# Two-layer decoder: the hidden keys of two attentions zeroed after the exponential, the normed input turned one period earlier

### Which function is being tuned?

```python
# both self attentions: 16 heads of 16 features; x is layer-normed first, the result is added to x
# layer 0 ("l0a"): biases, rotary embedding, causal mask
dots = einsum('bnih,bnjh->bnij', rope(q) * scale, rope(k))
attn = softmax(where(i < j, -100000.0, dots))
# layer 1 ("l1a"): causal mask with a window of 64 keys
weights = softmax(einsum('bhsd,bhtd->bhst', q, k) * 0.25 + where((j <= i) & (j > i - 64), 0, -inf))
# layer 1 to the context ("l1x"): RMS norm of q and k, then rotary embedding by position, no mask
attn = softmax(einsum('bhnd,bhmd->bhnm', rope(rms_norm(q)), rope(rms_norm(k))) / 4)
```

### Which lines change?

The pipeline has one stage more. The normed input of a sequence is formed at the beginning of VectorE's next period, and TensorE turns it behind the weighted values of that period instead of near the end; ScalarE copies it ahead of the maxima, and copies the turned attention output right behind the first exponential. In l1x the turned input uses another PSUM bank. VectorE takes the last of its four maxima behind the rotated q and k of l1x. The second mask matmul of l0a and l1a is gone: the exponentials are taken of unmasked scores, and the probabilities of hidden keys are then set to zero, in l0a by an affine_select of GpSimd (one per bank), in l1a by a minimum with a table of 0 and 2 on VectorE. The expert weights, which GpSimd halves into a high and a low part, are done in two chunks, one behind l0a's loop and one behind l0x's. Branches that no call takes are left out of the diff.

```diff
-    SC, PV = 3, 4
+    XN, PR, QK, SC, PV = 1, 2, 3, 4, 5
...
+        by_position = mask is not None and keep is None
...
-        xn_tp = turn_bank[:, 0:D]
+        xn_tp = (vm_bank if late else turn_bank)[:, 0:D]
...
             def scores_turned(b, par):
-                for g in range(HG):
-                    pe.wait_ge(max_done, 4 * b + g + 1)
-                    if mask is not None:
-                        pe.matmul(score_banks[g][:], mask[:],
-                                  k.ident_bf[:, None, :].broadcast_to([P, 4, S]), start=True, stop=True,
-                                  skip_group_check=True)
+                pe.wait_ge(max_done, 4 * b + 4)
...
             def weighted_values(b, vbuf):
-                pe.wait_ge(exp_done, 4 * b + 4)
+                pe.wait_ge(exp_done if mask is None else zeroed, 4 * b + 4)
                 pe.wait_ge(v_done, b + 1)
                 waits(pe, x_done, b)
...
             def body(t, phase, live):
-                par, other, sc = phase % 2, (phase - 1) % 2, (phase - SC) % 2
                 if live(SC):
-                    scores(t - SC, sc)
+                    scores(t - SC, (phase - SC) % 2)
                 if live(PV):
-                    weighted_values(t - PV, phase % 4)
-                if live(1):
-                    project_qk(t - 1, other)
+                    weighted_values(t - PV, (phase - PV) % 4)
+                if live(XN):
+                    turn_x(t - XN, (phase - XN) % 2)
+                if live(PR):
+                    project_qk(t - PR, (phase - PR) % 2)
                 if live(PV):
                     turn_o(t - PV)
-                if live(2) and late:
-                    turn_qk(t - 2)
+                if live(QK) and late:
+                    turn_qk(t - QK)
                 if live(SC):
                     turn_max(t - SC)
-                    scores_turned(t - SC, sc)
+                    scores_turned(t - SC, (phase - SC) % 2)
                     add_max(t - SC)
-                if live(0):
-                    turn_x(t, par)
                 if live(PV):
                     turn_o_n(t - PV)
-                if live(1):
-                    project_v(t - 1, other)
+                if live(PR):
+                    project_v(t - PR, (phase - PR) % 2)
                 if live(PV):
                     project_out(t - PV)
-                if live(1) and rotated and not late:
-                    turn_qk(t - 1)
+                if live(PR) and rotated and not late:
+                    turn_qk(t - PR)
...
+            def zero_hidden(b, g):
+                dve.wait_ge(exp_done, 4 * b + g + 1)
+                dve.tensor_tensor(probs_t[:, g, :, :], probs_t[:, g, :, :],
+                                  keep[:, None, :].broadcast_to([P, 4, S]), ALU.min
+                                  ).then_inc(zeroed, 1)
...
             def body(t, phase, live):
+                if live(XN):
+                    b = t - XN
+                    dve.wait_ge(norm.rstd_done, b + 1)
+                    waits(dve, xn_tp_done, b - 1)
+                    dve.tensor_scalar(xn[:, xp, :], seq(x, b), norm.mean_var[:, xp, 0:1],
+                                      norm.rstd[:, xp, :], ALU.subtract, ALU.mult
+                                      ).then_inc(xn_done, 1)
                 if live(0):
...
+                    waits(dve, xn_done, t - 1)
                     norm_statistics(dve, norm, k, x, t, par)
                 if live(SC):
...
+                    for g in range(HG - 1):
+                        head_max(t - SC, g)
+                if live(QK) and late:
...
+                if live(SC):
+                    head_max(t - SC, HG - 1)
+                    max_parts(t - SC)
...
+                if live(SC) and keep is not None:
+                    zero_hidden(t - SC, 0)
+                    zero_hidden(t - SC, 1)
                 if live(PV):
...
                     dve.tensor_tensor(seq(x, b), out_p, seq(x, b), ALU.add).then_inc(x_done, 1)
+                if live(SC) and keep is not None:
+                    zero_hidden(t - SC, 2)
+                    zero_hidden(t - SC, 3)
...
             def body(t, phase, live):
...
                     act.activation(o_wide[:], o_bank[:], ACT.Copy).then_inc(o_wide_done, 1)
+                if live(XN):
+                    b = t - XN
+                    act.wait_ge(xn_tp_done, b + 1)
+                    waits(act, v_p_done, b - 1)
+                    act.activation(xn_t[:, xp, :, :].rearrange("p c t -> p (c t)"), xn_tp,
+                                   ACT.Copy).then_inc(xn_t_done, 1)
...
                     exps(t - SC, 0)
-                if live(0):
-                    act.wait_ge(xn_tp_done, t + 1)
-                    waits(act, v_p_done, t - 1)
-                    act.activation(xn_t[:, par, :, :].rearrange("p c t -> p (c t)"), xn_tp,
-                                   ACT.Copy).then_inc(xn_t_done, 1)
-                if live(SC):
-                    exps(t - SC, 1)
                 if live(PV):
...
                     act.activation(o_t[:].rearrange("p c t -> p (c t)"), o_tp,
                                    ACT.Copy).then_inc(o_t_done, 1)
                 if live(SC):
-                    exps(t - SC, 2)
-                    exps(t - SC, 3)
+                    for g in range(1, HG):
+                        exps(t - SC, g)
...
             def body(t, phase, live):
+                if live(SC) and by_position:
+                    b = t - SC
+                    for g in range(HG):
+                        pool.wait_ge(exp_done, 4 * b + g + 1)
+                        pool.tensor_tensor(arrived[:, g:g + 1], k.eps[:, 0:1], k.eps[:, 0:1], ALU.add)
+                        pool.affine_select(probs_t[:, g, :, :], probs_t[:, g, :, :], [[0, 4], [1, S]],
+                                           ALU.is_ge, 0.0, base=0, channel_multiplier=-1
+                                           ).then_inc(zeroed, 1)
...
+            def halve(pool, n, chunks):
+                pool.wait_ge(loaded[n][0], 16)
+                for c in chunks:
+                    pool.tensor_copy(high[n][:, c, :], weights[n][:, c, :]).then_inc(halved[n], 1)
+                    pool.wait_ge(halved[n], 2 * c + 1)
+                    pool.tensor_tensor(low[n][:, c, :], weights[n][:, c, :],
+                                       high[n][:, c, :].bitcast(F32), ALU.subtract
+                                       ).then_inc(halved[n], 1)
...
+                            pool_after=lambda pool: halve(pool, "L0_experts", [0]))
...
+            heads_attention(nc, "l1a", x, k, w["L1_attn_w_in"], w["L1_attn_w_out"], mask=window, keep=table["keep"],
+                            scale=HD ** -0.5, loads=[loaded["L1_attn_w_in"], loaded["L1_attn_w_out"]])
...
+        np.where((key.T > q.T) | (key.T <= q.T - 64), 0.0, 2.0)], 1).astype(np.float32)}
```

More of the change, by code:

```diff
@@ L179, in heads_attention @@
         o_t = sb("o_t", [P, KC, S])
+        if by_position:
+            arrived = sb("arrived", [P, HG])
+        if mask_by_dve:
+            masked = sb("masked", [P, HG, 4, S], BF16)
         score_banks = [bank(f"scores{i}") for i in range(HG)]
@@ L226, in turn_x @@
                 pe.wait_ge(xn_done, b + 1)
-                if rotated:
+                if late:
+                    waits(pe, v_done, b - 1)
+                    waits(pe, max_t_done, b - 3)
+                elif rotated:
                     waits(pe, qk_t_done, b - 1)
@@ L245, in project_qk @@
                         for c in range(KC):
-                            last = pe.matmul(qk_bank[:], left[:, par, c, :], right[:, c, 0:2 * D],
+                            last = pe.matmul(qk_bank[:, 0:width], left[:, par, c, :],
+                                             right[:, c, 0:width],
                                              start=n == c == 0, stop=n == 2 and c == KC - 1)
+                    if ctx_t is not None:
+                        pe.wait_ge(c_high_done, b + 1)
+                        for n, (left, right) in enumerate(((c_high, w_high), (c_high, w_low),
+                                                           (c_low, w_high))):
+                            if n == 2:
+                                pe.wait_ge(c_low_done, b + 1)
+                            for c in range(KC):
+                                last = pe.matmul(qk_bank[:, D:2 * D], left[:, par, c, :],
+                                                 right[:, c, D:2 * D],
+                                                 start=n == c == 0, stop=n == 2 and c == KC - 1)
                 elif rotated:
@@ L279, in turn_qk @@
                 pe.wait_ge(rot_done, b + 1)
-                if not late:
+                if late:
+                    waits(pe, qk_t_done, b)
+                else:
                     pe.wait_ge(xn_t_done, upto(b + 2))
@@ L298, in scores @@
                                          start=j == 0, stop=True, skip_group_check=True)
```

(105 more changed lines are left out.)

122 lines of the change are left out of this document (52 added, 70 removed).

### What did one profiled run look like?

One profiled execution on the slowest core, in us unless ns is written; L12 is line 12 of the kernel. 1 busy time (PEld: TensorE's weight loads), 2 busy tenths in 40 slices (PEclk: granted clock), 3 DMA queues, 4 the chain that ended last, 5 costly groups with the idle time before them and its releaser, 6 DMA issues. The chain is left out here.

```text
span 1711.5 us, 45661 instructions
## 1 busy us (share of the span) xinstructions
PE 1464.5 (86%) x16654; PEld 1100.0 (64%) x16654; DVE 1127.2 (66%) x2829; ACT 674.2 (39%) x1590; POOL 534.1 (31%) x652
## 2 busy tenths in 40 slices
PE   2899999997998999997999999985999999822866
PEld 1677777765996777775777777754777777611323
DVE  4777777763776888885444444434776777757987
ACT  0344444432332111111444444432555555533844
POOL 2333323350111111110000000006888888714007
PEclk9999999998999999998999999997999999975987
DMA  7000000000110000000000000000000000010002
GB/s 261 2 2 0 0 0 0 0 2 16 34 31 19 1 0 0 0 0 1 2 1 0 0 0 0 2 2 16 15 12 12 15 12 13 8 51 0 1 7 92
DMA packets 31919, 26.98 MB, mean 16 GB/s; under 512 B 3033, under 2 KB 30177, under 8 KB 31585
## 3 DMA queue, kind: packets, MB, share of 16 engines
q1 hardware_dynamic: 30528, 25.64, 4.6%
q10 hardware_dynamic: 1312, 0.29, 0.1%
HBM read 21.73 MB, written 4.19 MB: 15 GB/s over the span
## 5 line engine op out<-in xcount | busy, mean ns | idle before, releaser
L605 POOL TENSOR_TENSOR l1x_rms<-l1x_sum_sq,minus_half 128x32 f32<-128x32 f32 x32 | 185.1, 5785 | 2.5
L928 DVE SCALAR_TENSOR_TENSOR x_all<-l0f_pair,l0f_weight,x_all 128x256 f32 (+1 forms) x256 | 123.2, 481 | 34.1 <-PE l0f_pair L894 27.0
L501 DVE TENSOR_TENSOR x_all<-l1a_o_bank,x_all 128x256 f32 (+1 forms) x32 | 13.6, 425 | 138.4 <-PE l1a_o_bank L368 138.4
L122 POOL TENSOR_TENSOR l1a_var_eps<-l1a_mean_var,eps 128x1 f32<-128x1 f32 x32 | 6.1, 191 | 315.1 <-DVE l1a_mean_var L116 315.1
L509 ACT ACTIVATE l1a_probs_t<-l1a_scores 128x512 f32<-128x512 f32 x128 | 73.7, 616 | 65.6 <-PE l1a_scores L334 65.6
L509 ACT ACTIVATE l0a_probs_t<-l0a_scores 128x512 f32<-128x512 f32 x128 | 73.7, 617 | 65.1 <-PE l0a_scores L334 65.1
L589 POOL TENSOR_TENSOR l0a_by_sin<-l0a_qk,tables 128x256 f32<-128x256 f32 x64 | 58.3, 930 | 128.0 <-DVE l0a_qk L441 128.0
L417 DVE TENSOR_REDUCE l0a_neg_max<-l0a_scores 128x4 f32<-128x512 f32 x128 | 79.4, 682 | 28.1 <-PE l0a_scores L303 28.1
L417 DVE TENSOR_REDUCE l1a_neg_max<-l1a_scores 128x4 f32<-128x512 f32 x128 | 79.4, 683 | 25.1 <-PE l1a_scores L303 24.8
L894 PE MATMUL l0f_pair<-experts_high,l0f_xn_high 128*128 128x512 f32 x256 | 89.7, 431 | 0.0
L417 DVE TENSOR_REDUCE l1x_neg_max<-l1x_scores 128x4 f32<-128x512 f32 x128 | 79.5, 683 | 8.6 <-PE l1x_scores L296 8.1
(11 more groups left out here) (330 smaller groups left out, 4008.8 us busy)
## 6 DMA issues: line engine op xcount, KB each, us to landing
l0x_c_t<-in_ctx_t SPq DMA_DIRECT2D x32, 128.0 KB, 2.1
l1x_c_t<-in_ctx_t SPq DMA_DIRECT2D x32, 128.0 KB, 2.1
out<-x_all SPq DMA_DIRECT2D x8, 512.0 KB, 2.9
x_all<-in_x SPq DMA_DIRECT2D x1, 3584.0 KB, 13.1
L_experts_sb<-in_L_experts SPq DMA_DIRECT2D x1, 2048.0 KB, 12.1
L_attn_w_in_sb<-in_L_attn_w_in SPq DMA_DIRECT2D x2, 768.0 KB, 9.3
L_xattn_w_in_sb<-in_L_xattn_w_in SPq DMA_DIRECT2D x2, 768.0 KB, 14.6
l1f_down_raw<-in_w_down SPq DMA_DIRECT2D x1, 704.0 KB, 6.8
```

What stands on the lines that cost most here:

```text
L122: pool.tensor_tensor(n.var_eps[:, par, :], n.mean_var[:, par, 1:2], k.eps[:, 0:1], ALU.add).then_inc(n.eps_added, 1)
L501: dve.tensor_tensor(seq(x, b), out_p, seq(x, b), ALU.add).then_inc(x_done, 1)
L605: pool.tensor_tensor(rms[:], sum_sq[:], k.minus_half[:, 0:2 * H], ALU.pow).then_inc(rms_done, 1)
L928: dve.scalar_tensor_tensor(seq(x, b), pair_banks[e // 2][:, e % 2 * D:(e % 2 + 1) * D], weight[:, par, e:e + 1], seq(x, b), ALU.mult, ALU. ...
```

### What were the times without the change?

| what | value |
| --- | --- |
| median of 3 runs | 1712.68 us (1711.1 to 1719.55) |
| the profiled execution | 1714.25 us, its span 1711.5 us |
| busy, share of the span | TensorE 86%, VectorE 66%, ScalarE 39%, GpSimd 31% |
| mean granted TensorE clock | 0.947 of full speed |
| l0a, 60 to 385 us | TensorE busy 310.7 us, VectorE 245.4, ScalarE 135.4, GpSimd 106.9 |
| l1a, 815 to 1140 us | TensorE busy 314.9 us, VectorE 141.6, ScalarE 143.2, GpSimd 19.8 |
| l1x, 1165 to 1500 us | TensorE busy 298.2 us, VectorE 231.9, ScalarE 186.9, GpSimd 276.4 |

### What happened to the run time?

Change in run time: -5.1%.

The kernel after takes 1626.71 us (median of 4 runs, 1626.52 to 1628.21), the kernel before 1714.2 us beside it; the ratio is 0.9488, with an interval of 0.9463 to 0.9514. That is 87.5 us less, where 73 us were forecast.

The account below looks back on a forecast made before the run. TensorE was taken to set the period in all three attentions. Gains of 32 + 32 + 8 + 11 less 4 and 6 made 73 us, from 1712.7 to about 1640 us, range 1618 to 1668.

Parts of the forecast that it names:

- The mask product: Both masked attentions: removing four bf16 matmuls per sequence from TensorE's path saves 32 us in the first, 32 in the windowed.
- The new order: Normed input's turn leaves the period's tail: 8 us in the windowed attention, 11 us in the late-rotated one.
- The windowed attention: 32 us from the second mask product, 8 us from moving the normed input's copy, 4 us off for VectorE's minima.
- the 4 us for VectorE's four minima: Minima of about 0.69 us each delay the next maxima by about TensorE's room; 4 us taken off.
- The third attention (l1x): 11 us: Late-rotated attention loses the normed input's copy and a 0.41 us wait: 0.35 us of 0.7 counted, 11 us.
- The half that was taken off for GpSimd's power: Third attention: power of 5.8 us per sequence brings GpSimd close to the period, so 0.35 us of 0.7 counted.
- GpSimd's zeroing: 128x512 elements zeroed four times per sequence, 0.6 to 1.0 us each, hidden between exponentials and next weighted values.
- The slow side of the forecast: Zeroing takes GpSimd 2.3 us per group, 12.6 us a period against 10.8; ends at about 1730 us; chance of slower 0.04.
- 6 us for one more pipeline stage and for the later halving of the experts: One more stage in each attention, and expert halving starting behind the last zeroing, cost about 6 us.

### Why was the prediction right, and where its sum was off?

The kernel takes 87.5 us less, where 73 were forecast. The cause that was named is the right one: in the two masked attentions TensorE's queue sets the period, and what leaves the queue, or no longer waits in it, shortens the kernel. Three things did. The second mask product is gone, which brings the turned scores 0.86 us nearer to the maxima in each period. ScalarE copies the attention output earlier, so that the output projection starts 0.79 us behind the projection of the values instead of 1.36. And the normed input is formed and turned early enough that no wait for it takes the product's place.

The evidence: with the mask products put back in the new order the kernel took 1674.77 us instead of 1626.71; with the mask change alone, in the old order, 1688.9 us; the kernel before took 1715.1 beside these two. The order alone gains 41 us, the mask change alone 25, both 88. The 22 us above their sum exist only together (5.12% less 2.37% and 1.48% of 1715 us, each ratio uncertain by about 0.3%, so the 22 by some 8; the spans of the three attentions give 24).

The prediction added the parts up as if each were worth the same without the other, and it had their sizes wrong in opposite directions. It put 64 us on the mask products, which gave 47 on top of the new order and 25 without it, and 19 us on the new order, which gave 41 alone and 62 on top of the mask change. That the sum came within 15 us of the measured gain is in part luck.

- **The mask product was to be worth 32 us in each masked attention (l0a and l1a). Mis-sized, and dependent on the order.** The 32 us were nearly its whole busy time (33.7 and 32.8 us). What its removal brings is how much sooner the turned scores start, 0.86 us per sequence, or 27 us in 31 periods. Measured from first to last scores, taking it out gave 24.5 us in the first attention and 26.8 in the windowed one with the new order, and 8.1 and 23.5 with the old one. In the old order of the first attention TensorE then waited 0.80 us in each period for the normed input, 22 us in all: before, the input had been ready 0.06 us ahead of it.
- **The new order was to be worth nothing in the first attention. This is the step that failed.** The prediction counted the new order only for the windowed attention (8 us) and the third one (11 us); it looked at waits of the trace before, where the first attention in its steady part shows none on the normed input. With the mask products in place the new order shortened this attention's span by 21.4 us, most of it by the output copy (next point). And a wait for the normed input was hidden behind the mask product that the change removes. With the mask change and the early output copy in place and the rest of the order, the normed input with it, left as it was, the kernel took 1682.43 us. The rest of the order then shortened the first attention's span by 31.3 us: 22 are the wait for the normed input, and 10 a later turn of q and k, which there came behind VectorE's reading of the turned input.
- **The early output copy was no term of the sum.** With it behind the second exponential again, the kernel took 1647.79 us: 22 us more, 10.7 of them in the first attention. The wait that it ends was in the trace before: 11.6 us in the steady part of the first attention, 0.4 us a period at the output projection.
- **The windowed attention: 32 + 8 - 4 = 36 us forecast, 32.0 measured.** The 36 is close for the wrong terms: the mask product gave 26.8 us of the 32, the new order alone 5.2 of the 8, and the 4 us for VectorE's four minima were not lost (without them the span was 301.7 us against 301.6). What the earlier copy gained here was partly given back at the start of the next period, where the weight loads wait longer for the last exponential: 0.71 us in this row, 0.33 in the kernel before. That this wait limits the gain was not tried by itself.

```profile
906.68 0.98 PEld L326 LDWEIGHTS l1a_scores<-l1a_k_t,l1a_q_t 32*128 32x128 f32 x32 [0.71 <-ACT l1a_probs_t L580]
```

- **The third attention (l1x): 11 us forecast, 7.4 measured.** The half that was taken off for GpSimd's power was right in kind and too small. With the power replaced by a product the kernel took 1608.0 us and this attention's span fell from 309.8 to 295.4 us: as the kernel stands, the power sets its period (10.0 us, and 9.5 without it).
- **GpSimd's zeroing, estimated at 0.6 to 1.0 us, hidden: as measured.** An affine select of 128x512 took 0.643 us, with the one-column addition ahead of it (0.308 us on average) 0.95, and without any zeroing the first attention's span was 296.1 us against 294.4. The Trainium skill, GPSIMD Engine Reference, section 4.1, has one-input work on GpSimd at roughly line rate and two-input work about 2x slower than VectorE; the trace agrees in kind. One-input work took 0.92 ns per column (1.89 us for a copy of 2048) to 1.26 (this select). Two-input work took 2.2 ns per column (4.52 us for a difference of 2048) to 3.6 (0.93 us for a product of 256), VectorE's product of 512 columns 1.35: 1.6 to 2.7 times as long. The slow side of the forecast, 2.3 us per select, did not come up.
- **6 us for one more pipeline stage and for the later halving of the experts: not there.** The time between the last scores of the first attention and the first of the windowed one is 417.2 us before and 417.6 after; from the start to the first scores it is 0.4 us longer, from the windowed attention to the third 2.6 us shorter, behind the last scores 0.2 longer.

In sum the trace is 86.9 us shorter where 73 were forecast: 13.9 us more in the first attention (45.9, not 32), 4.0 less in the windowed one, 3.6 less in the third, and 7.6 more outside of them (1.6 gained, not 6 lost).

### What carries over to other kernels?

Before an instruction is taken out of the queue that sets the period, ask which other engine's result the queue will then reach too early; a wait that the trace does not show can lie hidden under the instruction, and the removal is worth its length only when that producer moves as well (here 8 us without, 24.5 with, in the first attention). A small copy on the path deserves the first free slot, ahead of long work that nobody waits for yet: here one place earlier behind the exponentials was worth 22 us. Work can be moved to engines off the path at no cost in time, as long as it ends before its reader comes round: here 207 us of zeroing.

### What did the runs show of the hardware?

Some instructions of VectorE took up to 1.95 times as long beside GpSimd, and which of the two began first decided which one was held up. The normed input of l0a (min/median/max in ns), in the kernel before and after:

```profile
L468 DVE TENSOR_SCALAR l0a_xn<-x_all,l0a_mean_var,l0a_rstd x32: 415/791/798, 29.7 to 360.2; 128x256 f32 x24, 128x256 f32<-128x256 f32 x8
```

```profile
L468 DVE TENSOR_SCALAR l0a_xn<-x_all,l0a_mean_var,l0a_rstd x32: 403/405/890, 30.2 to 315.2; 128x256 f32 x24, 128x256 f32<-128x256 f32 x8
```

One period of the kernel before, where VectorE's instructions began second:

```profile
152.54 1.83 POOL L589 TENSOR_TENSOR l0a_by_sin<-l0a_qk,tables 128x256 f32<-128x256 f32 x2 [3.88 <-DVE l0a_qk L441]
...
153.73 0.79 DVE L468 TENSOR_SCALAR l0a_xn<-x_all,l0a_mean_var,l0a_rstd 128x256 f32 x1
...
154.34 0.78 POOL L596 TENSOR_TENSOR x_all<-x_all,L_attn_bo_sb 128x256 f32 x1
154.44 1.22 DVE L477 TENSOR_TENSOR l0a_qk_rot<-l0a_by_cos,l0a_by_sin 128x512 f32<-128x512 f32 x1
```

GpSimd's half of the rotation ran until 154.37 us; the normed input, begun at 153.73, ended 0.15 us behind that, after 0.79 us instead of 0.41. The rotated q and k, begun 0.10 us behind GpSimd's addition of the output bias, took 1.22 us instead of 0.69. In the kernel after that addition lies elsewhere, and the same product begins first:

```profile
142.38 0.69 DVE L548 TENSOR_TENSOR l0a_qk_rot<-l0a_by_cos,l0a_by_sin 128x512 f32<-128x512 f32 x1 [0.18 <-POOL l0a_by_sin L671]
...
142.44 0.69 POOL L679 TENSOR_TENSOR l0a_arrived<-eps 128x1 f32<-128x1 f32 x1
```

Now VectorE keeps its 0.69 us, and GpSimd's one-column addition, begun 0.06 us behind it, takes 0.69 us, where the next ones take 0.19. VectorE's product with the cosines, which begins 0.04 us ahead of GpSimd's half of the rotation in the kernel before (152.50 us), kept 0.69 us too. The longest normed inputs after, 0.89 us, began while a one-column addition of GpSimd ran, with an affine select right behind it (at 144.47 us: 0.88 us long, the select from 144.57 to 145.20). In these rows, then, the one that began second was held up, and what GpSimd had running or right behind it came first.

The Trainium skill, GPSIMD Engine Reference, section 1, says that GpSimd shares its SBUF interfaces with VectorE and that instructions with two SBUF inputs, or in a mode that uses both ports, contend. The trace agrees for the products with two SBUF inputs, with the lengths above. The normed input reads one SBUF tile and two columns of scalars and is held up as well; that it runs in such a mode no run here shows. The minima of VectorE in l1a, with GpSimd mostly idle beside them, took 0.69 us.

The 0.79 us of the normed input in the old order is also a part of the 0.80 us wait that the kernel with the mask change alone shows: there too GpSimd's half of the rotation ran until 143.11 us, and the normed input, begun at 142.47, ended at 143.26. At 0.41 us it would have ended 0.38 us earlier, so about half of the wait would be GpSimd's doing. That is worked out from the rows; no run tried it.
